# A compressed interaction tower on one core: the G products as two matmuls of 64 rows each

**Profile.** One profiled execution on the slowest core, in us unless ns is written; L12 is line 12 of the kernel. 1 busy time (PEld: TensorE's weight loads), 2 busy tenths in 40 slices (PEclk: granted clock), 3 DMA queues, 4 the chain that ended last, 5 costly groups with the idle time before them and its releaser, 6 DMA issues.

```text
span 1164.0 us, 17363 instructions
## 1 busy us (share of the span) xinstructions
PE 1118.4 (96%) x4502; PEld 792.7 (68%) x4502; DVE 861.2 (74%) x1470; ACT 907.4 (78%) x3207; POOL 683.0 (59%) x612
## 2 busy tenths in 40 slices
PE   1879899999999999999999999999999999999999
PEld 0656667676767767677667867677667876767656
DVE  3568878788886578888786677889797568878740
ACT  1566788898986689798887679888888578889951
POOL 7888887576774447668584355847575332323330
PEclk9989999999999999999999999999999999999989
DMA  7654332333344432323334532322342622211020
GB/s 229 182 121 122 94 85 75 84 75 86 92 120 111 105 91 75 84 75 91 85 100 109 136 85 74 84 75 75 84 119 76 165 77 78 73 54 49 1 108 1
DMA packets 53495, 107.80 MB, mean 93 GB/s; under 512 B 11505, under 2 KB 25201, under 8 KB 52498
## 3 DMA queue, kind: packets, MB, share of 16 engines
q1 hardware_dynamic: 36994, 87.71, 28.1%
q10 hardware_dynamic: 8208, 16.86, 5.0%
q0 software_dynamic: 8192, 2.11, 2.0%
HBM read 102.44 MB, written 4.20 MB: 92 GB/s over the span
## 4 chain that ended last, share of the span: by engine, by line
PE 83%; ACT 6%; issue 1%; DVE 0%; ACTq 0%; DVEq 0%
PE acc L732 17%; PE y_act_ps L821 13%; PE y_act_ps L825 13%; PE y_act_ps L823 13%; ACT batch_sb L517 5%; PE small_ps L793 5%; PE g_ps L778 5%; PE y_dve_ps L825 4%; PE y_dve_ps L821 4%; PE y_dve_ps L823 4%; PE small_ps L772 1%; PE y_act_ps L849 1%; PE y_dve_ps L849 0%; PE acc L878 0%; PE y_dve_ps L878 0%
## 5 line engine op out<-in xcount | busy, mean ns | idle before, releaser
L517 ACT ACTIVATE batch_sb<-y_act_ps,x0t_sb 128x128 f32<-128x128 f32 x3072 | 823.4, 444 | 173.5 <-PE y_act_ps L825 167.4
L405 POOL TENSOR_TENSOR acc<-acc 128x768 f32<-128x768 f32 (+2 forms) x192 | 243.4, 1268 | 354.0 <-DVE acc L704 343.9
L678 DVE SCALAR_TENSOR_TENSOR batch_sb<-y_dve_ps,x0t_sb,batch_sb 128x128 f32<-128x128 f32 x1024 | 286.9, 341 | 206.6 <-PE y_dve_ps L825 202.5
L391 POOL DMA_INDIRECT xg<-in_table,rows_chunk x256 | 339.0, 1324 | 71.3 <-issue 64.0
L821 PE MATMUL y_act_ps<-w1h,x1h 128*128 128x512 f32 x768 | 360.3, 469 | 13.0 <-DVE x1l L607 5.6
L825 PE MATMUL y_act_ps<-w1h,x1l 128*128 128x512 f32 x768 | 303.0, 395 | 0.0
L823 PE MATMUL y_act_ps<-w1l,x1h 128*128 128x512 f32 x768 | 301.9, 393 | 0.0
L732 PE MATMUL acc<-z,w_sb 128*128 128x512 f32 x510 | 241.6, 593 | 0.0
L704 DVE TENSOR_TENSOR acc<-acc,batch_sb 128x1536 f32<-128x1536 f32 x128 | 225.5, 1762 | 8.0 <-DVE batch_sb L678 0.6
L821 PEld LDWEIGHTS y_act_ps<-w1h,x1h 128*128 128x128 f32 x768 | 145.1, 189 | 87.5 <-issue 26.6
L624 DVE TENSOR_TENSOR z<-xi,xs 128x1024 f32<-128x1024 f32 (+1 forms) x135 | 177.1, 1311 | 9.9 <-issue 7.5
(11 more groups left out here) (71 smaller groups left out, 551.3 us busy)
## 6 DMA issues: line engine op xcount, KB each, us to landing
xs<-x_scratch SPq DMA_DIRECT2D x256, 256.0 KB, 3.8
w_sb<-in_w ACTq DMA_DIRECT2D x52, 256.0 KB, 3.9
g_sb<-in_w SPq DMA_DIRECT2D x2, 2048.0 KB, 11.2
xg<-in_table,rows_chunk POOLq DMA_INDIRECT x256, 3.5
x_scratch<-xg SPq DMA_DIRECT2D x64, 64.0 KB
xi<-x_scratch SPq DMA_DIRECT2D x30, 128.0 KB, 2.7
xs<-x_scratch SPq DMA_DIRECT2D x30, 128.0 KB
batch_sb<-in_w ACTq DMA_DIRECT2D x3, 1024.0 KB, 7.1
```

Source lines behind the costliest of these rows:

```text
L391: nc.gpsimd.indirect_dma_start(out=xg[:, s, j * DIM:(j + 1) * DIM], out_offset=None, in_=table, in_offset=bass.IndirectOffsetOnAxis(ap=row ...
L405: nc.gpsimd.tensor_tensor(acc[:, par, 0:width, :], acc[:, par, 0:width, :], acc[:, par, width:2 * width, :], ALU.add).then_inc(folded, 1)
L517: last = nc.scalar.activation(batch_sb[:, b, i, n * H:(n + 1) * H], y_act_ps[i][:, n * H:(n + 1) * H], ACT.Copy, scale=scale_of(par, q, f))
L678: last = nc.vector.scalar_tensor_tensor(out=slot, in0=y_dve_ps[j % 2][:, n * H:(n + 1) * H], scalar=scale_of(par, q, f), in1=slot, op0=ALU ...
```

**Timings so far.**

| | before |
|---|---|
| time, median of 3 runs | 1159.79 us (1151.23 to 1160.3) |
| profiled execution: time | 1165.92 us |
| profiled execution: span | 1164.0 us, mean granted TensorE clock 0.991 |
| busy TensorE / ScalarE / VectorE / GpSimd | 1118.4 / 907.4 / 861.2 / 683.0 us |
| chain that ended last | TensorE 83%, ScalarE 6% of the span |

**Computes.**

```python
def cin(input, W0, b0, W1, b1, W2, b2):        # input = e, [512, 64, 16]
    x_vec, outs = input, []
    for W, b in [(W0, b0), (W1, b1), (W2, b2)]:  # 128 outputs each
        z = einsum('bhd,bfd->bhfd', x_vec, input)
        z = z.reshape(B, h * f, d)
        x_vec = einsum('oc,bcd->bod', W, z) + b[None, :, None]
        outs.append(x_vec.sum(axis=2))
    return concatenate(outs, axis=1)             # [512, 384]
h = concatenate([cin(e, ...), dense_ctx], axis=1)
h = maximum(h @ W_top1 + b_top1, 0)
h = maximum(h @ W_top2 + b_top2, 0)
y = h @ W_top3
```

**Modification.** Each quarter's G becomes two matmuls with 64 rows (4 batch rows) each, into two banks, and `x0bd` shrinks to 4 x 65 columns for 64 partitions; its 65th column per batch row is one, so G's 65th column holds the plain sums, and the eight sums matmuls are gone. The G matmuls stand behind unit 2 of a batch (units 14, 22, 30, 38), ScalarE copies each with two ACTIVATEs in that same batch, and copies the sums once per four chunks. The two transposes of x0 stand behind units 42 and 46, each with its own copy. The items for the second chunk move from units 34 to 55 of the first chunk to units 41 to 59, and VectorE's split of x1 there goes ahead of its multiply of the last batch. At the end of the kernel the sums are multiplied after W2.

```diff
-G_AFTER = {20: 0, 25: 1, 30: 2, 34: 3}
-X0T_AFTER = 29
-W2_AFTER = [40 + 3 * p // 2 for p in range(W2P)]
+HB = GPQ // 2
+GF = FIELDS + 1
+HP = P // 2
+G_AFTER = {14: 0, 22: 1, 30: 2, 38: 3}
+X0T_AFTER = {42: 0, 46: 1}
+W2_AFTER = [42 + 4 * p // 3 for p in range(W2P)]
...
-MAKE_BD_AFTER = {1: (0,), 3: (1,), 5: (2,), 6: (3,)}
-COPY_G_AFTER = {5: 0, 6: 1, 7: 2, 8: 3}
-COPY_X0T_AFTER = 7
+MAKE_BD_AFTER = {1: (0,), 2: (1,), 4: (2,), 6: (3,)}
+COPY_G_AFTER = {3: 0, 5: 1, 7: 2, 9: 3}
+COPY_X0T_AFTER = {10: 0, 11: 1}
-FIRST_X1_AFTER = 13
+FIRST_X1_AFTER = 14
...
-FIRST_ITEM_AFTER = {34: 0, 37: 1, 39: 2, 42: 3, 44: 4, 47: 5, 49: 6, 52: 7, 55: 8}
+FIRST_ITEM_AFTER = {41: 0, 43: 1, 45: 2, 47: 3, 49: 4, 52: 5, 54: 6, 57: 7, 59: 8}
-FIRST_MAKE_ITEM_AFTER = {4: 0, 5: 1, 6: 2, 7: 3, 8: 4, 9: 5, 10: 6, 11: 7, 12: 8, 13: 9, 14: 10, 15: 11}
+FIRST_MAKE_ITEM_AFTER = {9: (0, 1), 10: (2, 3), 11: (4, 5), 12: (6,), 13: (7, 8), 15: (9, 10, 11)}
...
-        x0bd = sb("x0bd", [P, 2, GPQ, FIELDS])
-        g_sb = sb("g_sb", [P, FIELDS, GB])
+        x0bd = sb("x0bd", [P, 2, HB, GF])
+        g_sb = sb("g_sb", [P, GF, GB])
...
-        x0t_ps = small_ps[:, 0:2 * P]
-        s2_ps = small_ps[:, 2 * P:2 * P + CB]
-        g_ps = pb("g_ps", [P, GPQ * FIELDS])
-        g_last_ps = [g_ps, acc0]
+        x0t_ps = small_ps[:, 3 * P:4 * P]
+        g_ps = pb("g_ps", [P, NC])
+        g_halves = [g_ps[:, 0:HB * GF], small_ps[:, 0:HB * GF]]
+        g_last_halves = [g_halves, [acc0[:, 0:HB * GF], y_dve_ps[1][:, 0:HB * GF]]]
-        x3_ps = small_ps[:, 3 * P:3 * P + GB]
+        x3_ps = g_ps[:, 3 * P:3 * P + GB]
...
             def copy_g(g, c, q):
                 act.wait_ge(g_done, at(g, c, NQ, q + 1 - NQ))
-                bank = g_last_ps[q % 2] if isinstance(g, int) and GC * g + c == NCHUNK else g_ps
-                b = (c - 1) % GC * CB + q * GPQ
-                nc.scalar.activation(g_sb[:, :, b:b + GPQ].rearrange("p f b -> p b f"),
-                                     bank[:].rearrange("p (b f) -> p b f", f=FIELDS),
-                                     ACT.Copy).then_inc(g_ready, 1)
+                halves = g_last_halves[q % 2] if isinstance(g, int) and GC * g + c == NCHUNK else g_halves
+                for half in range(2):
+                    b = (c - 1) % GC * CB + q * GPQ + half * HB
+                    last = nc.scalar.activation(g_sb[:, :, b:b + HB].rearrange("p f b -> p b f"),
+                                                halves[half].rearrange("p (b f) -> p b f", f=GF), ACT.Copy)
+                last.then_inc(g_ready, 1)
...
+                    if k == 0 and j == FIRST_X1_AFTER + 1:
+                        split_x1(g, c)
                     dve.wait_ge(y_act, at(g, c, 3 * BATCHES, 3 * j + 1))
...
             def make_g(g, c, q):
-                if q == 0:
-                    pe.wait_ge(folded, at(g, c, FOLD_STEPS * NQ, 0))
-                    for e in range(NQ):
-                        mm = nc.tensor.matmul(s2_ps[:, e * GPQ:(e + 1) * GPQ], x2t[:, par, e, :], mask,
-                                              start=True, stop=True)
-                    mm.then_inc(s2_done, 1)
+                pe.wait_ge(folded, at(g, c, FOLD_STEPS * NQ, FOLD_STEPS * (q + 1 - NQ)))
...
                 pe.wait_ge(x0bd_ready, at(g, c, NQ, q + 1 - NQ))
-                nc.tensor.matmul(bank[:], x2t[:, par, q, :], x0bd[:, q % 2, :, :].rearrange("p b f -> p (b f)"),
-                                 start=True, stop=True).then_inc(g_done, 1)
+                for half in range(2):
+                    rows = slice(half * HP, (half + 1) * HP)
+                    mm = nc.tensor.matmul(halves[half], x2t[rows, par, q, :],
+                                          x0bd[rows, q % 2, :, :].rearrange("p b f -> p (b f)"),
+                                          start=True, stop=True)
+                mm.then_inc(g_done, 1)
...
-                    if k != NCHUNK - 1 and u == X0T_AFTER:
-                        transpose_x0((c + 1) % GC, g + (c + 1) // GC + 1)
+                    if k != NCHUNK - 1 and u in X0T_AFTER:
+                        m = X0T_AFTER[u]
+                        if m == 0 and k != 0:
+                            pe.wait_ge(g_ready, at(g, c, NQ, 0))
+                        if m == 1:
+                            pe.wait_ge(x0t_half_ready, at(g, c, 1, 1))
+                        transpose_x0((c + 1) % GC, g + (c + 1) // GC + 1, m)
...
-            for q in range(NQ):
+                if m >= M1 - 2:
+                    make_g(NG - 1, GC, m - (M1 - 2))
+            for q in range(2, NQ):
                 make_g(NG - 1, GC, q)
-                if q > 0:
-                    pe.wait_ge(s2_ready, NCHUNK)
-                    top1(q - 1, 1)
-            top1(M1 - 1, 1)
             for p in range(W2P):
                 use_w2(NG - 1, p)
+            pe.wait_ge(s2_ready, NG)
+            for m in range(M1):
+                top1(m, 1)
```

More of the change, by code:

```diff
@@ L136, in cin_tower @@
         const_sb = sb("const_sb", [P, GPQ + P + 2])
-        mask = const_sb[:, 0:GPQ]
+        mask = const_sb[:, 0:HB]
         ident = const_sb[:, GPQ:GPQ + P]
@@ L169, in cin_tower @@
         ids_sb = acc[:, 0, 0:NCHUNK * GATHERS // H, :].rearrange("p n h -> p (n h)").bitcast(I32)
-        w1_raw = g_sb
+        w1_raw = g_sb[:, 0:FIELDS, :]
         w0b_sb = batch_sb[:].rearrange("p a b n -> p (a b n)")[:, 0:T0 * H]\
@@ L237, in cin_tower @@
         x0t_done = sem("x0t_done")
+        x0t_half_done = sem("x0t_half_done")
+        x0t_half_ready = sem("x0t_half_ready")
         x0t_ready = sem("x0t_ready")
@@ L244, in cin_tower @@
         x0bd_ready = sem("x0bd_ready")
-        s2_done = sem("s2_done")
         s2_ready = sem("s2_ready")
+        x0bd_ones = sem("x0bd_ones")
         g_done = sem("g_done")
@@ L453, in _, with copy_x0t @@
                 make_w1h(p)
[L455 to L458, removed]
+            def copy_x0t(par, m, done):
+                if m == 0:
+                    act.wait_ge(x0t_half_done, done - 1)
+                    nc.scalar.activation(x0t_sb[:, par, m, :], x0t_ps, ACT.Copy).then_inc(x0t_half_ready, 1)
+                else:
+                    act.wait_ge(x0t_done, done)
+                    nc.scalar.activation(x0t_sb[:, par, m, :], x0t_ps, ACT.Copy).then_inc(x0t_ready, 1)
             def make_x1(g, c):
@@ L474, in _ @@
             act.wait_ge(x0t_first_done, 1)
-            nc.scalar.activation(x0t_sb[:, 0, 0, :], x0t_ps[:, 0:P], ACT.Copy).then_inc(x0t_first_ready, 1)
+            nc.scalar.activation(x0t_sb[:, 0, 0, :], x0t_ps, ACT.Copy).then_inc(x0t_first_ready, 1)
             make_half_x1(0, x1_first_ready)
@@ L478, in _, with copy_s2 @@
             act.wait_ge(x0t_done, 1)
-            nc.scalar.activation(x0t_sb[:, 0, 1, :], x0t_ps[:, P:2 * P], ACT.Copy).then_inc(x0t_ready, 1)
+            nc.scalar.activation(x0t_sb[:, 0, 1, :], x0t_ps, ACT.Copy).then_inc(x0t_ready, 1)
             def copy_g(g, c, q):
                 act.wait_ge(g_done, at(g, c, NQ, q + 1 - NQ))
-                bank = g_last_ps[q % 2] if isinstance(g, int) and GC * g + c == NCHUNK else g_ps
-                b = (c - 1) % GC * CB + q * GPQ
-                nc.scalar.activation(g_sb[:, :, b:b + GPQ].rearrange("p f b -> p b f"),
-                                     bank[:].rearrange("p (b f) -> p b f", f=FIELDS),
-                                     ACT.Copy).then_inc(g_ready, 1)
-            def copy_s2(g, c):
-                act.wait_ge(s2_done, at(g, c, 1, 0))
-                nc.scalar.activation(sums[:, 1, bass.ds(at(g, c, CB, -CB), CB)], s2_ps, ACT.Copy)\
+                halves = g_last_halves[q % 2] if isinstance(g, int) and GC * g + c == NCHUNK else g_halves
[4 more added lines that the diff above has]
+                last.then_inc(g_ready, 1)
+            def copy_s2(g):
+                act.wait_ge(g_ready, NQ * GC * g + NQ * GC)
+                nc.scalar.activation(sums[:, 1, bass.ds(GB * g, GB)], g_sb[:, FIELDS, :], ACT.Copy)\
                     .then_inc(s2_ready, 1)
@@ L525, in chunk @@
                     if k != 0 and j in COPY_G_AFTER:
-                        if COPY_G_AFTER[j] == 0:
-                            copy_s2(g, c)
                         copy_g(g, c, COPY_G_AFTER[j])
-                    if k != NCHUNK - 1 and j == COPY_X0T_AFTER:
+                        if c == GC and COPY_G_AFTER[j] == NQ - 1:
+                            copy_s2(g)
+                    if k != NCHUNK - 1 and j in COPY_X0T_AFTER:
                         if k != 0:
                             act.wait_ge(x0bd_ready, at(g, c, NQ, 0))
-                        copy_x0t(1 - par, at(g, c, 1, 2))
+                        copy_x0t(1 - par, COPY_X0T_AFTER[j], at(g, c, 1, 2))
                     if k == 0:
@@ L552, in _ @@
                     .then_inc(w2_rest_loaded[i - 1], 16)
-            copy_s2(NG - 1, GC)
             for q in range(NQ):
                 copy_g(NG - 1, GC, q)
+            copy_s2(NG - 1)
             copy_x3(NG - 1)
@@ L574, in _ @@
```

(47 more changed lines are left out.)

**Outcome.** The edit saved 1.4% of the run time.

| | before | after |
|---|---|---|
| time, median of 4 runs each, side by side | 1156.5 us (1151.23 to 1160.3) | 1140.13 us (1139.16 to 1143.33) |
| ratio, 95% interval | | 0.9863 (0.9827 to 0.9899) |
| profiled execution: time, span | 1165.92, 1164.0 us | 1139.21, 1137.4 us |
| mean granted TensorE clock | 0.991 | 1.000 |
| busy TensorE / ScalarE | 1118.4 / 907.4 us | 1096.1 / 908.8 us |

The change is faster by 16.4 us between these medians. The four runs of before lie far apart (1151.23, 1153.21, 1159.79 and 1160.3 us); 13 later ones, which the experiments are measured against, have the median 1153.26 us (1151.3 to 1164.83), and against that the change is 13.1 us faster. The profiled execution of before was a long one, so the two spans differ by more still (26.6 us).

The account below looks back on a forecast made before the run. TensorE, busy 271.79 of 272 us, was taken to set the time. Less 14 (sums matmuls), 9 (overlapping halves) and 1 to 3 us (first chunk), 1160 becomes some 1136 us, range 1117 to 1155.

Parts of the forecast that it names:

- 0.89 us for them per chunk: TensorE's queue, steady chunks: the eight sums matmuls cost 0.89 us per chunk; removing them saves 16 x 0.89 = 14 us.
- 9 to 14 us from halves that overlap: G pairs: one half's second pass beside the other's first saves 0.2 us per G, 14 us in all, 9 weighed with no overlap.
- The other side: Around G pairs: half-row matmuls don't overlap, each row change drains 0.16 us; about 1167 us; slower by over 1%: 0.08.
- the likeliest case: Whole kernel: sums matmuls gone, G halves partly overlapping, shorter first-chunk wait; some 1136 us; faster by over 1%: 0.74.
- up to 27 us: G pairs, all chunks: the saving if both passes of the two halves overlap, instead of 14 us.
- 3 us forecast: First chunk: TensorE's 3.6 us wait for VectorE's split of x1 shrinks, later items give part back; about 3 us less.

**Why the prediction was right, and which step of it was wrong.**

**The main cause.** The change is 16.4 us faster (1156.5 to 1140.13 us, ratio 0.9863), and against the 13 later runs of the kernel before 13.1 us (1153.26 us). The cause is that eight short matmuls per chunk, which summed x2, are gone from TensorE's queue; a 65th column of G, the product of x2 with x0, now holds the sums. With those matmuls alone taken out of the kernel before, in all chunks but one, the time was 1139.74 us against 1153.26, ratio 0.9876. The prediction took 0.89 us for them per chunk, from the starts in the timeline, and 14 us in all; a chunk without them was 0.87 us shorter (62.90 us, not 63.77). This term was right, and so was its ground: TensorE is busy 271.79 of 272 us of the steady time, so what leaves its queue leaves the time.

**The step that failed: 9 to 14 us from halves that overlap.** The change makes each G, one matmul on 128 rows over 512 columns, into a pair on 64 rows over 260 columns each. The prediction let the second pass of one half run beside the first pass of the other, which would save 0.2 us for each G. The overlap is more complete than that: both halves run both passes at the same time, at 583.74 and 583.74 us, then at 584.06 and 584.07. But a G costs 0.84 us as a pair and cost 0.86 us as one matmul on all rows: the term was put at 9 us and measured about 1 us (64 times 0.02). What the overlap saves is given back where TensorE goes from 128 rows to 64 and back. The sum: two passes of 0.22 us, 0.43, and the rest, 0.41 us, for the two borders, about 0.2 us each. Two runs show that the borders cost it. With one matmul on all 128 rows over the same 260 columns, G cost 0.44 us, and a chunk went from 62.74 to 61.15 us. With each pair issued twice in a row, into the same two banks, the second pair cost 0.44 us, two passes and nothing more.

The Trainium skill says on the page "TensorEngine Tiling (Array Packing)", under "Key Properties", that changing the tiling mode drains TensorE and that different tiles can load weights and multiply in parallel. The trace fits both: about 0.2 us is lost at each change, with no weight load run ahead, and the halves start within 0.01 us of each other; that it is a drain which takes the 0.2 us, the trace does not show.

**The other side was close.** The strongest way to a slower kernel was named in the prediction: no overlap, and 0.16 us for each change between full and half rows. The second half of it came true with 0.2 us. The first half didn't, and the full overlap paid for it. The two were weighed as parts of different cases, so the likeliest case had a cheap overlap without its price.

**What was luck.** 1136 us was forecast and 1140.13 measured, but the closeness is in part luck. The forecast took about 24 us off 1160, the median of three runs of the kernel before. Against the 13 later runs that starting point was 6.5 us too high, and the saving of 13 us was put 11 us too large; the two errors point in opposite directions.

**It could be read before.** At the end of the kernel before, a matmul on 16 rows stands between matmuls on 128. TensorE's timeline there, before the change:

```profile
1116.09 1.13 PE L849 MATMUL y_act_ps<-sums,xs 128*128 128x512 f32 x2
1117.15 1.12 PE L861 MATMUL y_act_ps<-xs,xi 16*128 16x512 f32 x2
1118.20 1.13 PE L849 MATMUL y_act_ps<-sums,xs 128*128 128x512 f32 x2
...
1152.08 1.02 PE L849 MATMUL y_dve_ps<-sums,xs 128*128 128x512 f32 x2
1152.94 1.02 PE L878 MATMUL y_dve_ps<-z,xs 128*128 128x512 f32 x2
```

Next to a matmul of 16 rows, the same matmul of two passes takes 1.06 us to the next start (and the one of 16 rows 1.05 to the next of 128); next to another of 128 rows it takes 0.86. The same 0.2 us stood there for each change of the number of rows, and 128 changes (two for each of 64 G) are about 26 us, as much as the up to 27 us that the prediction gave the full overlap.

**The first chunk: 3 us forecast, nothing measured.** The forecast took a wait of 3.6 us on VectorE's split of x1, at the end of the first chunk, as one of every execution, and let the later items give back only a part of it. With the moved items and the earlier split alone, the kernel took 1155.69 us against 1153.26, ratio 1.0012 (0.9983 to 1.0041). In its trace the wait for the split is gone, but TensorE waits 2.8 us for the later items instead; in an execution with the old order and without the sums matmuls the wait for the split was 1.8 us, not 3.6. In the two profiled executions the first chunk fell from 85.9 to 75.4 us, but that is no gain of the change: with the old order and without the sums matmuls it took 74.7 us. In the one profiled execution of before, VectorE had waited 7.5 us in front of an item, TensorE 4.6 us for the split behind it, and the granted clock was 0.55 between 75 and 86 us, most of it at 1.2 GHz; the gathered rows that the item is made from had been stored 3 to 9 us later than in the other five profiled executions.

**What stays open.** The last chunk and the end took 98.2 us after and 103.0 before. Without the sums matmuls, and with no fall of the clock, they took 99.4, so most of the difference is not shown to be the change's. The clock was at half speed for some stretches there in three of the six profiled executions (the kernel before, the one with the moved items and the earlier split alone, and the one with a single matmul on all rows); why in these was not tried.

**What to carry to other kernels.**

Two matmuls on half of the rows run side by side, but going from full rows to half rows and back cost 0.4 us here, as much as the overlap saved on 260 columns in two passes; by these figures packing pays where several such pairs stand in a row (the second pair cost 0.44 us, the first 0.84). In a queue that is never idle, price an added or removed matmul by the distance between its neighbours' starts: that gave 0.89 us of a measured 0.87, while the recorded durations overlap and say something else. A wait seen once in one profiled execution is not yet a wait of the kernel; ask whether other runs of the same code have it.

**What was not expected of the hardware.**

- Both passes of two float32 matmuls on different halves of the rows start within 0.01 us of each other, though each half was issued as a whole matmul of two passes, one after the other.
- At the changes from 128 to 64 rows the weight load did not run ahead: at the G shown it started with its own matmul, 0.36 us after the load before had ended, and it started so at all 62 places in that trace where a G follows a matmul on 128 rows; neighbours on 128 rows load during the matmul ahead.
